# VectorE waits for the rows of a unit of gathers at eight places between its one-hots

## What was changed

VectorE gets a wait on the landing semaphore of units 0 to 7, one at each of eight places of its program. Where a run of one-hots is now written as two calls, the operations and their order are the same as before. No operation is added, and nothing else changes.

```diff
+            def let_gathers_in(u):
+
+                dve.wait_ge(rows_landed[u % ROW_BUFS], landed(u))
...
             low_part(2, 0)
+            let_gathers_in(0)
             one_hots(1, 1, 3)
             low_part(1, 1)
             low_part(2, 1)
-            one_hots(1, 3, 9)
+            one_hots(1, 3, 6)
+            let_gathers_in(1)
+            one_hots(1, 6, 9)
             one_hots(2, 0, 2)
+            let_gathers_in(2)
             low_part(3, 0)
             one_hots(2, 2, 3)
             low_part(4, 0)
-            one_hots(2, 3, 7)
+            one_hots(2, 3, 5)
+            let_gathers_in(3)
+            one_hots(2, 5, 7)
             one_hots(3, 0, 2)
             low_part(5, 0)
+            let_gathers_in(4)
             one_hots(3, 2, 3)
             low_part(6, 0)
-            one_hots(3, 3, 7)
+            one_hots(3, 3, 5)
+            one_hots(3, 5, 7)
+            let_gathers_in(5)
             last_one_hots(0, 0, 2)
             low_part(7, 0)
             last_one_hots(0, 2, 3)
             low_part(8, 0)
-            last_one_hots(0, 3, 7)
+            let_gathers_in(6)
+            last_one_hots(0, 3, 5)
+            last_one_hots(0, 5, 7)
             low_part(9, 0)
+            let_gathers_in(7)
             low_part(10, 0)
-            last_one_hots(1, 0, 7)
+            last_one_hots(1, 0, 3)
+            last_one_hots(1, 3, 7)
```

## The program it belongs to

```python
e = jnp.stack([tbl_0[ids[:, 0]], ..., tbl_25[ids[:, 25]]], axis=1)     # 512 x 26 x 128
combined = jnp.concatenate([dense_features[:, None, :], e], axis=1)    # 512 x 27 x 128
interactions = jnp.einsum('bfd,bgd->bfg', combined, combined)
z = jnp.concatenate([dense_features, interactions[:, iu, ju]], axis=1) # iu, ju: upper triangle
h = jnp.concatenate([z, dense_features], axis=1)
h = jnp.maximum(h @ W_top1 + b_top1, 0.0)
h = jnp.maximum(h @ W_top2 + b_top2, 0.0)
y = h @ W_top3
```

## Where the time went without the edit

| | us |
|---|---|
| time, median of 3 | 157.5 (155.84 to 157.75) |
| profiled execution, its own time | 154.25 |
| its span | 152.4 |
| TensorE matmuls busy | 109.5 (72%) |
| VectorE busy | 61.3 (40%) |
| ScalarE busy | 52.8 (35%) |
| GpSimd busy | 79.5 (52%) |
| chain that ended last, share of TensorE / issue / DMA / GpSimd | 55% / 21% / 11% / 5% |

### Its profile

How to read it: one execution, slowest core, us unless ns; L and a number is a source line. 1 busy time by engine, 2 the same in 40 slices (tenths; PEclk the granted TensorE clock), 3 DMA queues, 4 the chain that set the end, 5 groups by cost and what they waited for, 6 DMA issues and landing times.

```text
span 152.4 us, 3589 instructions
## 1 busy us (share of the span) xinstructions
PE 109.5 (72%) x1573; PEld 93.2 (61%) x1573; DVE 61.3 (40%) x122; ACT 52.8 (35%) x98; POOL 79.5 (52%) x71
## 2 busy tenths in 40 slices
PE   5998980699999693022113996745898999699694
PEld 4785860578888692021001994734797797697592
DVE  6999996079495526410000003002502214211521
ACT  4855550496795910064000001024132213413310
POOL 6789999788787777877770007074454200000000
PEclk9999999569999999555555599999789999999999
DMA  3999959229998211121220001011111000000000
GB/s 87 283 287 345 372 141 337 60 52 245 355 236 206 59 44 47 52 51 53 52 52 17 4 4 34 22 39 34 34 52 39 22 0 4 4 0 4 4 0 1
DMA packets 8224, 14.22 MB, mean 93 GB/s; under 512 B 2050, under 2 KB 4590, under 8 KB 8209
## 3 DMA queue, kind: packets, MB, share of 16 engines
q1 hardware_dynamic: 6289, 10.07, 22.0%
q0 software_dynamic: 1920, 3.94, 9.8%
HBM read 14.00 MB, written 0.00 MB: 92 GB/s over the span
## 4 chain that ended last, share of the span: by engine, by line
PE 55%; issue 21%; DMA 11%; POOL 5%; ACT 5%; DVE 2%; POOLq 0%; ACTq 0%
PE ps L761 12%; DMA rows<-in_gather_tables,index 11%; PE ps L785 8%; PE ps L710 6%; PE ps L752 6%; PE ps L713 5%; PE ps L730 5%; PE ps L835 5%; PE ps L734 4%; POOL rows L260 4%; PE ps L778 2%; PE ps L773 1%; ACT hi L344 1%; PE ps L842 1%; ACT feat L383 1%
## 5 line engine op out<-in xcount | busy, mean ns | idle before, releaser
L260 POOL DMA_INDIRECT rows<-in_gather_tables,index x60 | 77.8, 1296 | 39.4 <-PE ps L752 22.7
L761 PE MATMUL ps<-feat 128*32 128x26 f32 x1024 | 18.8, 199 | 29.0 <-issue 26.6
L761 PEld LDWEIGHTS ps<-feat 128*32 128x32 f32 x1024 | 14.6, 115 | 33.9 <-issue 29.9
L404 ACT ACTIVATE feat<-ps 128x384 f32<-128x384 f32 (+2 forms) x17 | 8.5, 505 | 58.2 <-PE ps L752 56.9
L710 PE MATMUL ps<-onehot,hi 128*128 128x512 f32 (+2 forms) x60 | 26.5, 441 | 0.7 <-DVE onehot L533 0.7
L713 PE MATMUL ps<-onehot,lo 128*128 128x512 f32 (+2 forms) x60 | 25.5, 425 | 0.0
L533 DVE TENSOR_SCALAR onehot<-ids_rep,row_no 128x1024 fp32r<-128x1024 int32 (+2 forms) x31 | 19.3, 666 | 6.0 <-issue 5.1
L730 PE MATMUL ps<-onehot,hi 128*128 128x256 f32 (+1 forms) x64 | 18.1, 315 | 1.3 <-ACT onehot L379 1.3
L734 PE MATMUL ps<-onehot,lo 128*128 128x256 f32 (+1 forms) x64 | 16.8, 295 | 0.0
L562 DVE STREAM_TRANSPOSE turned<-ps 128x416 f32<-128x416 f32 x8 | 4.5, 596 | 28.4 <-PE ps L761 28.4
L710 PEld LDWEIGHTS ps<-onehot,hi 128*128 128x128 f32 (+2 forms) x60 | 12.7, 212 | 4.0 <-DVE onehot L533 1.3
(11 more groups left out here) (53 smaller groups left out, 94.4 us busy)
## 6 DMA issues: line engine op xcount, KB each, us to landing
raw<-in_tbl SPq DMA_DIRECT2D x8, 448.0 KB
ids_rep<-in_ids_oh SPq DMA_DIRECT2D x4, 512.0 KB, 7.3
rows<-in_gather_tables,index POOLq DMA_INDIRECT x60
w_pairs_sb<-in_w_pairs SPq DMA_DIRECT2D x1, 702.0 KB
raw<-in_tbl SPq DMA_DIRECT2D x2, 320.0 KB
raw<-in_tbl SPq DMA_DIRECT2D x2, 256.0 KB
w_dense_sb<-in_w_dense SPq DMA_DIRECT2D x1, 512.0 KB
w_sb<-in_w SPq DMA_DIRECT2D x1, 512.0 KB
```

Source lines behind the costliest of these rows:

```text
L260: pool.indirect_dma_start(out=rows[:, u % ROW_BUFS, m, :], out_offset=None, in_=gather_tables, in_offset=bass.IndirectOffsetOnAxis(ap=inde ...
L761: last = nc.tensor.matmul(ps_gram_rows[t % 2][s * Q:(s + 1) * Q, q, 0:G1], feat[:, t, q, s, :], feat[:, t, q, s, 1:F], start=True, stop=True)
```

## Measured

The kernel now needs 8.6% less time.

The changed kernel takes 142.8 us (median of 10 runs, 140.91 to 147.65); the kernel before, run beside it, 155.43 us (10 runs, 154.31 to 157.75). The ratio is 0.9139, with a 95% interval of 0.9082 to 0.9196: about 13 us faster, more than twice the 6 us that were forecast. Some executions of a kernel are slowed by a few per cent and are left out of all ratios; the profiled execution of after, 143.44 us (span 141.6 us), is one of them, some 2 us above the others.

What follows compares the result with a forecast made beforehand. VectorE's unbroken run holding GpSimd's sixth gather, and the gather burst setting the second half's start, were taken as bounds. The gather 9 us sooner, less 3.4, leaves about 6: 157.5 - 6 = 151.5 us, range 146 to 158.

Steps and rivals of the forecast that it cites:

- the unbroken run of VectorE held the gather: First half: VectorE's one-hots and low parts, ending at 25.5 us, hold GpSimd's sixth gather, 15.55 us long, until 26.3.
- the second wait would free it, near 17.3 us: After three of eight one-hots, at about 16.5 us, VectorE's stop lets the sixth gather end 9 us sooner than 26.3.
- five more one-hots, 3.4 us, would hold GpSimd again: After the second wait, VectorE's remaining five one-hots hold GpSimd, taking 3.4 us off the 9 us gained.
- 9 - 3.4 = 5.6 us: Net lead at GpSimd: sixth gather 9 us sooner, less 3.4 us of one-hots holding GpSimd again; about 6 us.
- the gathers keep their pace: Sixteen gathers from 26.6 to 50 us went at 1.46 us each; same pace expected, keeping 6 us to the burst's end.
- TensorE's slow stretch from 58 to 84 us belongs to the burst: TensorE busy only 4.8 us there while GpSimd issues 18 gathers; the burst sets when the second half starts.
- what is behind it keeps its length: Nothing behind the burst of gathers changes, so the 6 us come off the kernel's 157.5 us.
- the waits would cost 2 to 3 us each at first: VectorE's added waits cost 2 to 3 us each at first, little later, delaying one-hots.
- the forecast had put 1.6: At the second wait, the rows land perhaps 1.6 us after the sixth gather ends.
- The other way that was weighed: Eight waits cost VectorE 16 us or more, TensorE starves, pair products start late: about 162 us; slower by over 2%: 0.15.
- the slack before the pair products: TensorE has slack from 58 to 84 us, which offsets one-hots delayed by the waits.
- The 5.6 us that TensorE waited for unit 1: First half: TensorE idles 5.6 us for unit 1's rows and gets that back, offsetting delayed one-hots.

## Afterwards

### Why it came out so, and which step of the prediction failed

**The cause.** The kernel before lost about 14 us on GpSimd's side because one gather that GpSimd was issuing, the sixth, was held from 10.77 to 26.32 us, for as long as VectorE ran one-hots and low parts without a gap. The gathers behind it came 14 us later, the last of the burst of 45 still 11 us later, and TensorE's work in the second half gets going only 2 to 4 us after that one. The change makes VectorE stop for 0.81 us at 11.86 us; the gather ends at 12.68, the burst at 68.97 instead of 80.07 us, and the kernel takes 142.8 instead of 155.4 us (the forecast had set out from 157.5). This was tested. One stop of 0.59 us at the same place, made with a wait on TensorE instead of the gathers, gives the same: 139.8 us against 154.5. With only the first of the eight waits the profiled run took 140.5 us, its burst ending at 68.3 us. The other seven waits cost little and give nothing once the first is there.

**That the unbroken run of VectorE held the gather: right.** In all eight traces of this case the held gather ended 0.82 or 0.83 us after VectorE first stopped: at 26.32 before, 12.68 after, 12.72 with one wait on TensorE in place of all eight, 17.47 with the first of the eight left out, 30.62 with slower one-hots that made VectorE's run 4.3 us longer.

**That the second wait would free it, near 17.3 us: this step failed.** The prediction counted on the second wait alone, as if the first passed at once. It did not: the rows of unit 0 were there only at 12.67 us, 5.7 us after the last gather of the unit had ended, so VectorE stopped there already. With the first wait taken out and the other seven kept the gather ended at 17.47 us, as forecast for the second, and the kernel took 145.3 us. This mistake is worth some 5 us: the gather ended 4.8 us sooner than that with the first wait in.

**That five more one-hots, 3.4 us, would hold GpSimd again: this step failed too.** After the first gap no gather took more than 2 us in any trace, though VectorE ran from 12.5 to 40 us without a gap in the kernel whose only wait is one on TensorE. Gathers beside it took 0.94 to 1.49 us. The term of 3.4 us should have been 0. Instead of 9 - 3.4 = 5.6 us the seventh gather came 13.6 us sooner.

**That the gathers keep their pace, so that the whole lead reaches the end of the burst: only up to the 23rd.** There the lead was 14.6 us. At the end of the burst it was 11.1 us: the 34th gather started 2.93 us late, for want of a buffer that a transpose of TensorE frees, in the stretch (36 to 54 us) in which TensorE crept.

**That TensorE's slow stretch from 58 to 84 us belongs to the burst, and that what is behind it keeps its length: right in the main.** From the end of the burst to the end of the span there are 72.3 us before and 72.6 after. With only the first wait they are 70.4, with all but the first 69.7, with one wait on TensorE 69.0, with slower one-hots 72.4, with six gathers fewer 70.9, so the span follows the burst's end to within 4 us while that moves over 16. Taking six gathers out of the burst, with the sixth gather held as before and every instruction of the other engines as it was, made the kernel 8.5 us faster (ratio 0.9446). Moving nine gathers of the burst behind the pair products let a call of 64 of them run in 0.75 us, and made other work creep where the gathers then were.

How gathers slow TensorE is not shown. It is not that each of them does: in the changed kernel TensorE was busy for 11.39 of 11.50 us beside nine gathers, from 54.0 to 65.5 us. Nor do the traces show that TensorE lacked instructions. What is taken for its instruction queue moved no packet between 56 and 86 us before, and none from 62 to 72 us after the change. But before the change TensorE crept until 83.32 us and the next packet started at 86.75; in between it ran more than 80 matmuls without a stall, with instructions that it must have had already.

The Trainium skill, "Runtime: NRT & Kernel Launch", § Instruction fetch mechanics, says that each engine's sequencer fetches its instructions in 16 KiB blocks over a DMA queue of its own, and that crossing a block is mostly hidden. The size agrees (12 packets, 0.20 MB in all on that queue), and so does the rest: TensorE was at work again before the packet behind its creep moved.

**That the waits would cost 2 to 3 us each at first: too much.** The first two cost 0.81 and 0.42 us, and the trace shows no stop at the other six, as the gathers came early once the sixth was free. Where the gather was freed only by the second wait, with the first taken out, that wait alone cost 4.90 us: the rows landed 4.1 us after the gather's end, where the forecast had put 1.6. The other way that was weighed, all eight waits at 2 us or more and about 162 us for the kernel, did not come true; no trace has eight such stops. What did happen is that the first half's lookups ended 7 us later (64.1 against 56.9 us), since 36 to 54 us became the stretch in which TensorE crept; the slack before the pair products took that up, as the prediction said it would for a delay.

**The 5.6 us that TensorE waited for unit 1: not worth its length.** The wait is gone after the change. But with six gathers taken out of the burst of the kernel before it was still there (5.7 us) and the kernel gained 8.5 us all the same, and the lookups after the change end later, not sooner.

**What stays open.** Why one gather is caught, and why none is again after the first gap. VectorE's run was unbroken from 4.18 us already; four gathers, the second to the fifth (4.45 to 10.46 us), got through it ahead of the sixth, and in one trace it was the third that was held. How gathers make TensorE creep, and why not always, stays open too. The Trainium skill, "SBUF — State Buffer", § Who interferes with whom, says that VectorE in a fast mode that uses both of its ports takes an exclusive lock on ports it shares with GpSimd, for the whole instruction, and that GpSimd then fully blocks. A full block until VectorE stops agrees with the trace (15.55 us). Three things differ, and the measurement decides. The section has operations on two tensors contend with GpSimd's reads and not with its writes; here, with comparisons of two tensors, a chain of them that began at 9.66 us held the gather from its start at 10.16 us to 22.8 us, and other operations held it for the rest of its 20.46 us. After one gap an unbroken run of one-hots and low parts let gathers pass at 0.94 to 1.49 us each. And the same page, § A bandwidth-pool intuition that's wrong, puts the end of the blocked operation about 0.115 us behind VectorE's; here it was 0.83 us. None of this was followed further, so the port is not shown to be the cause.

### What to carry to other kernels

When one GpSimd-issued gather in a trace is ten times as long as its neighbours, look at where it ends, not only at its length: here it ended 0.82 or 0.83 us after VectorE first stopped, in all eight traces, and one gap of 0.6 us, made early with a wait that is met a little late, was worth 9% of the kernel. Price an engine's backlog by where its last item ends and by what starts only then; the idle time it causes close by (5.6 us here) may be worth nothing. A stretch with few matmuls and "issue" ahead of each, beside a burst of gathers, was shortened here by fewer gathers in it and by gathers that were over sooner. A quiet instruction queue in it proves nothing: look whether the engine runs freely again before the next packet moves, as it did here.

### What was not expected of the hardware

- A held gather is not helped by slower VectorE operations, only by a gap: the gather took 20.46 us with comparisons of 1.2 us each, 1.86 us with a gap of 0.59 us.
- The gather needs the start of the gap, not its length: after a gap of 0.59 us it still ended 0.83 us from the gap's start, with VectorE busy again for the last 0.23 us.
- Gathers at 1.25 us each load the DMA engines by only 17% (66 to 84 us, kernel before), and still 64 small matmuls took 17.8 us at half clock beside them, 0.75 us at full clock without them. Nine gathers at about the same pace left TensorE's lookups in the changed kernel alone (busy 11.39 of 11.50 us).
